# Another order of the seven block products and of the side jobs in a two-layer graph attention kernel

## The diff under test

The order of block products, of the copies and additions between them, and the jobs of the m phase at which the other steps stand are different. Two further differences: each tile has its own semaphore for its turn, so that a tile can be turned in the middle of the h phase (`late`), and the steps SA, SY of the first pair and SX, SL of the first pair stand in the h phase. The waits for the x loads are separate steps. In the one pass that makes the second layer's weights, the three stages lie in other row tiles.

```diff
-PRODUCTS = ((0, 2), (0, 5), (0, 1), (0, 3), (0, 6), (1, 2), (0, 7), (1, 4), (0, 4), (1, 5), (1, 1), (1, 3), (1, 6),
+PRODUCTS = ((0, 2), (0, 5), (0, 1), (0, 3), (1, 2), (0, 6), (1, 4), (0, 7), (1, 5), (0, 4), (1, 1), (1, 3), (1, 6),
             (1, 7))
...
+    return [*[("TX", t, 1) for t in turns], *only(early, ("EL",)), ("HP", 0, 2), ("HP", 0, 5), ("HK", 0, 5), ("S", 5),
+            ("UC", 0), ("U", 0), ("HP", 0, 1), ("UC", 1), ("HK", 0, 1), ("HA", 0, "d+b"), ("HH", 0, 11), ("HP", 0, 3),
+            *only(has_next, ("T", 0)), *only(early, ("YH", 0)), ("U", 1), ("EX",), ("HL", 0, 11), ("EM",),
+            ("HP", 1, 2), *only(early, ("YL", 0)), ("HP", 0, 6), ("HK", 0, 6), ("EP",), *only(has_next, ("TL", 0)),
+            ("HA", 0, "c+b"), ("HP", 1, 4), ("HK", 1, 4), ("HH", 0, 12), ("HL", 0, 12), *only(early, ("YH", 1), ("YL", 1)),
+            *only(has_next, ("adj",)), *only(norm, ("XL", 0, 1), ("XL", 1, 1)), ("HP", 0, 7), ("HA", 0, "t+b"),
+            ("HH", 0, 22), ("HL", 0, 22), *turn(3), ("ET",), ("HP", 1, 5), ("HK", 1, 5), *only(has_next, ("T", 3), ("TL", 3)),
+            ("HP", 0, 4), ("HH", 0, 21), ("HL", 0, 21), *turn(2), *only(has_next, ("T", 1)), ("HP", 1, 1), ("HK", 1, 1),
+            ("HA", 1, "d+b"), *only(has_next, ("TL", 1), ("SA", 0), ("T", 2)), ("HH", 1, 11), ("HL", 1, 11),
+            *only(has_next, ("TL", 2), ("SA", 1)), ("HP", 1, 3), ("HP", 1, 6), ("HK", 1, 6), ("HA", 1, "c+b"),
+            ("HH", 1, 12), ("HL", 1, 12), *only(has_next, ("SY", 0)), ("C", 0), ("HP", 1, 7), ("HA", 1, "t+b"),
+            ("HA", 1, "e+b"), ("HH", 1, 22), ("HL", 1, 22), ("HH", 1, 21), ("HL", 1, 21),
+            *only(has_next, ("SX", 0), ("SL", 0))]
...
-    extra = {0: [("C", 1), ("SY", 0), ("SX", 0), ("SA", 1), ("CE", 1), ("SL", 0)],
-             1: [("A",), ("F", 0), ("SY", 1), ("SX", 1)], 2: [], 3: [("C", 2), ("CE", 2)], 4: [("F", 1)], 5: [],
-             6: [("C", 3), ("CE", 3)], 7: [("F", 2)], 8: [("F", 3)], 9: [], 10: [], 11: []}
-    more = {1: [("SL", 1)]}
+    contexts = {0: [("C", 1), ("SY", 1), ("SX", 1), ("CE", 1), ("SL", 1)], 2: [("F", 0)], 3: [("C", 2), ("F", 1)],
+                4: [("A",)], 5: [("CE", 2)], 6: [("C", 3)], 7: [("CE", 3)], 8: [("F", 2)], 9: [("F", 3)]}
+    more = {}
     if norm:
-        more = {2: [("X", 0, 2), ("SL", 1)], 3: [("N", 0, 2)], 4: [("X", 1, 2)], 5: [("N", 1, 2), ("RL", 0)],
-                6: [("X", 2, 2)], 7: [("N", 2, 2), ("RL", 1)], 8: [("TX", 0, 2), ("X", 3, 2)],
-                9: [("N", 3, 2), ("RL", 2), ("TX", 1, 2), ("RL", 3)], 11: [("TX", 2, 2)]}
+        more = {1: [("X", 0, 2), ("X", 1, 2)], 2: [("N", 0, 2), ("N", 1, 2)], 3: [("XL", 2, 2), ("RL", 0)],
+                4: [("XL", 3, 2), ("RL", 1)], 6: [("X", 2, 2), ("N", 2, 2)], 7: [("X", 3, 2)], 8: [("N", 3, 2)],
+                9: [("RL", 2)], 10: [("RL", 3), ("TX", 0, 2), ("TX", 1, 2)]}
+        contexts[2] = more.pop(2) + contexts[2]
     elif kind == "plain":
-        more = {1: [("SL", 1)], 3: [("RL", 0), ("RL", 1)], 5: [("RL", 2), ("RL", 3)], 6: [("TX", 0, 2)], 7: [("TX", 1, 2)],
-                9: [("TX", 2, 2)], 10: [("TX", 3, 2)]}
+        more = {3: [("RL", 0), ("RL", 1)], 4: [("RL", 2), ("RL", 3)], 6: [("TX", 0, 2)], 10: [("TX", 1, 2), ("TX", 2, 2)],
+                11: [("TX", 3, 2)]}
...
-    return h_phase_steps(turns, True, norm, early) + [("SA", 0), ("CE", 0)] + m_phase_steps(extra)
+    extra = {k: contexts.get(k, []) + more.get(k, []) for k in range(K_SIDES)}
+    return h_phase_steps(turns, late, True, norm, early) + [("CE", 0)] + m_phase_steps(extra)
...
-            (*EARLY, True, iteration_steps((3,), "norm", True)),
-            (EARLY[1], half - 2, True, iteration_steps((3,), "norm")),
+            (*EARLY, True, iteration_steps((2,), (3,), "norm", True)),
+            (EARLY[1], half - 2, True, iteration_steps((2,), (3,), "norm")),
...
                         act.wait_ge(s_made, 8 * N + 4 * p + 2 * i + 2)
-                        wait_from(act, h_full, len(PRODUCTS) * N)
+                        if first >= 0:
+                            act.wait_ge(h_full, product_count(G, p, 7))
```

More of the change, by code:

```diff
@@ L84, in m_phase_steps, with h_phase_steps @@
     return steps
-def h_phase_steps(turns=(), has_next=True, norm=False, early=False):
+def h_phase_steps(turns=(), late=(), has_next=True, norm=False, early=False):
     def only(flag, *some):
         return list(some) if flag else []
[L92 to L103, removed]
@@ L106, with turn @@
-SPLIT_FIRST = {0: [("SY", 0), ("SX", 0)], 1: [("SY", 1), ("SX", 1)]}
-def iteration_steps(turns, kind, early=False):
+    def turn(*tiles):
+        return [("TX", t, 1) for t in tiles if t in late]
+    return [*[("TX", t, 1) for t in turns], *only(early, ("EL",)), ("HP", 0, 2), ("HP", 0, 5), ("HK", 0, 5), ("S", 5),
[11 more added lines that the diff above has]
+            *only(has_next, ("SX", 0), ("SL", 0))]
@@ L112, in iteration_steps @@
+def iteration_steps(turns, late, kind, early=False):
     if kind == "last":
-        return h_phase_steps((), False) + [("C", 1), ("CE", 0), ("C", 2), ("CE", 1), ("F", 0), ("C", 3), ("CE", 2),
-                                           ("F", 1), ("CE", 3), ("F", 2), ("F", 3)]
+        return h_phase_steps((), (), False) + [("C", 1), ("CE", 0), ("C", 2), ("CE", 1), ("F", 0), ("C", 3), ("CE", 2),
+                                               ("F", 1), ("CE", 3), ("F", 2), ("F", 3)]
     norm = kind == "norm"
-    extra = {0: [("C", 1), ("SY", 0), ("SX", 0), ("SA", 1), ("CE", 1), ("SL", 0)],
-             1: [("A",), ("F", 0), ("SY", 1), ("SX", 1)], 2: [], 3: [("C", 2), ("CE", 2)], 4: [("F", 1)], 5: [],
-             6: [("C", 3), ("CE", 3)], 7: [("F", 2)], 8: [("F", 3)], 9: [], 10: [], 11: []}
@@ L132, in iteration_steps @@
-    for k in range(K_SIDES):
-        extra[k] = extra[k] + more.get(k, [])
-    return h_phase_steps(turns, True, norm, early) + [("SA", 0), ("CE", 0)] + m_phase_steps(extra)
+        more = {1: [("RES",)], 2: [("WL", 0)], 3: [("WL", 1)], 4: [("WT", 0), ("WB", 0)], 5: [("WA", 0), ("WT", 1)],
+                6: [("WC", 0), ("RL", 0), ("RL", 1), ("WB", 1)], 7: [("WA", 1)], 8: [("WC", 1), ("WL", 2)],
+                10: [("WT", 2), ("WB", 2), ("WA", 2)], 11: [("WC", 2), ("RL", 2), ("RL", 3)]}
+    extra = {k: contexts.get(k, []) + more.get(k, []) for k in range(K_SIDES)}
@@ L142, in regions @@
     second = [("P", 2), ("P", 3), sides[1], sides[2]]
-    extra = {0: [("R", t) for t in T_ORDER], 1: [("X", 0, 2), ("A",), ("SA", 0)],
[5 rows of a table removed]
+    extra = {0: [("R", t) for t in T_ORDER], 1: [("X", 0, 2), ("A",), ("SA", 0), ("SA", 1)],
[6 rows of a table added]
     for k in range(9):
@@ L152, in regions @@
     at = early.index(("M", 0, 2, 4))
-    every = (0, 1, 2, 3)
     half = groups // 2
     return [(-1, 0, False, first + early[:at] + second + early[at:]),
-            (0, 1, False, iteration_steps(every, "norm")),
-            (*EARLY, True, iteration_steps((3,), "norm", True)),
-            (EARLY[1], half - 2, True, iteration_steps((3,), "norm")),
[L159 to L164, removed]
+            (0, 1, False, iteration_steps((0, 1), (2, 3), "norm")),
+            (*EARLY, True, iteration_steps((2,), (3,), "norm", True)),
+            (EARLY[1], half - 2, True, iteration_steps((2,), (3,), "norm")),
+            (half - 2, half - 1, False, iteration_steps((2,), (3,), "plain")),
+            (half - 1, half, False, iteration_steps((), (), "change")),
+            (half, half + 1, False, iteration_steps((0, 1), (2, 3), "plain")),
+            (half + 1, groups - 2, True, iteration_steps((), (), "plain")),
+            (groups - 2, groups - 1, False, iteration_steps((), (), "next")),
+            (groups - 1, groups, False, iteration_steps((), (), "last"))]
 def gnn_kernel(nc, x, adj, w_left, w_right, w_lin, b_lin, ln_a, ln_b, h1, adj_t, out):
@@ L261, in gnn_kernel @@
         h_loaded = [sem(f"h_loaded{i}") for i in range(TILES)]
-        h_turned = sem("h_turned")
+        h_turned = [sem(f"h_turned{i}") for i in range(TILES)]
         p_hi = sem("p_hi")
@@ L415, in norm_count @@
             return 32 * X + 16 * (t // 2) - 16
-        def turn_count(N, n):
-            return 4 * N + n - 4
         def split_count(N, t):
@@ L441, in w_rows @@
         def w_rows(j):
-            return 2 if j == 1 else 0
+            return 2 if j else 0
         def w_loads(fi, j):
-            return 16 * TURNS * 2 * (fi + 1 if j == 1 else 2 * fi + j // 2 + 1)
+            return 16 * TURNS * 2 * (2 * fi + j if j else fi + 1)
         def hl_half(p, c, part):
@@ L545, in walk @@
                             sp.dma_start(tile_rows(h0, X, t), row_slot(X, t)).then_inc(n_stored[t % 2], 16)
-                            if t in (1, 2):
-                                sp.wait_ge(n_stored[(t + 1) % 2], norm_count(X, t - 1))
-                                load_rows(X, t + 1)
                     if kind == "XL":
[L552 to L556, removed]
+                        t = step[1]
```

(17 more changed lines are left out.)

## What the kernel has to compute

```python
h = jnp.maximum(_layernorm(x, axis=-1), 0.0)
for l in range(2):
    m_left = jnp.einsum('bsh,oh->bso', h, W_left[l])
    m_right = jnp.einsum('bsh,oh->bso', h, W_right[l])
    u_left = jnp.einsum('bih,bjh->bij', h, m_left) / temper
    u_right = jnp.einsum('bih,bjh->bij', h, m_right) / temper
    u = u_left * adj_tri + u_left * diag_mask + u_right * jnp.swapaxes(adj_tri, 1, 2)
    delta_exp_u = jnp.exp(u) * adj
    attention = delta_exp_u / (jnp.sum(delta_exp_u, axis=2, keepdims=True) + 1e-10)
    h_lin = jnp.einsum('bsh,oh->bso', h, W_lin[l]) + b_lin[l]
    ctx = jnp.matmul(attention, h_lin)
    h = jax.nn.relu(_layer_norm(ctx, ln_a[l], ln_b[l]))
return x + h
```

## The kernel as it stood

| | us |
|---|---|
| median of three runs | 2991.56 |
| the profiled execution's own time | 2993.55 |
| its span | 2991.8 |
| PE busy | 2706.6 (90%) |
| PEld busy | 2380.1 (80%) |
| DVE busy | 1907.9 (64%) |
| ACT busy | 905.0 (30%) |
| POOL busy | 709.1 (24%) |
| a first-layer pass, from its first block product (1068.26) to that of the next (1163.54) | 95.3 |
| a second-layer pass, in the same way (1913.95 to 1999.47) | 85.5 |

### Profiler output for the unedited kernel

The page is one execution under the profiler, slowest core; times in us unless marked ns, Lnnn a source line. Parts: engine busy times, 40 slices in busy tenths (PEclk is TensorE's granted clock), DMA queues, the critical chain, the costliest instruction groups (busy, mean ns, idle before and its releaser), DMA issues.

```text
span 2991.8 us, 41662 instructions
## 1 busy us (share of the span) xinstructions
PE 2706.6 (90%) x13324; PEld 2380.1 (80%) x13324; DVE 1907.9 (64%) x3606; ACT 905.0 (30%) x1511; POOL 709.1 (24%) x641
## 2 busy tenths in 40 slices
PE   7788988899889988899898799999999999999997
PEld 6677877788777877788786788888888888888886
DVE  5555666566556655566556676666766666667666
ACT  4332333233322333233332223222222332222222
POOL 6212321233112221222113222112222211122220
PEclk9899999999999999999999899999999999999998
DMA  8577567766677556755568556666655556666542
GB/s 264 133 213 206 174 181 200 212 188 171 165 185 200 142 154 168 202 168 145 148 155 202 127 156 162 172 195 189 183 141 154 162 164 174 195 189 174 147 151 94
DMA packets 618392, 516.45 MB, mean 173 GB/s; under 512 B 508000, under 2 KB 526432, under 8 KB 618336
## 3 DMA queue, kind: packets, MB, share of 16 engines
q10 hardware_dynamic: 70976, 296.77, 32.2%
q1 hardware_dynamic: 547360, 218.96, 30.1%
HBM read 416.55 MB, written 94.90 MB: 171 GB/s over the span
## 4 chain that ended last, share of the span: by engine, by line
PE 39%; issue 36%; DVE 10%; POOL 9%; ACT 2%; SPq 2%; DMA 2%; POOLq 0%; DVEq 0%; ACTq 0%
PE pm L757 23%; PE pu L858 6%; PE pm L858 4%; POOL hs L718 4%; POOL rows L678 3%; PE pu L828 2%; SPq L484 2%; DVE mask L1134 2%; PE pc L858 2%; DVE side L1221 2%; PE pc L880 1%; DVE col L1225 1%; DVE side L1158 1%; POOL col L738 1%; DVE side L1231 1%
## 5 line engine op out<-in xcount | busy, mean ns | idle before, releaser
L757 PE MATMUL pm<-ht,wr 128*128 128x512 f32 (+1 forms) x6930 | 1661.3, 397 | 134.9 <-DVE gt L1055 131.5
L757 PEld LDWEIGHTS pm<-ht,wr 128*128 128x128 f32 x6930 | 1310.2, 191 | 424.1 <-DVE gt L1055 129.7
L678 POOL TENSOR_TENSOR rows<-rows 128x384 f32<-128x384 f32 x280 | 300.1, 1093 | 974.3 <-DVE ht L1055 939.1
L1055 DVE TENSOR_TENSOR gt<-pm,gt 128x512 fp32r<-128x512 f32 x384 | 262.8, 688 | 412.2 <-ACT gt L965 407.6
L965 ACT CAST gt<-pm 128x512 fp32r<-128x512 f32 x384 | 221.8, 583 | 945.1 <-PE pm L757 945.1
L858 PE MATMUL pm<-wl,hs 128*128 128x384 f32 x1152 | 248.6, 363 | 125.9 <-ACT side L996 125.9
L858 PEld LDWEIGHTS pm<-wl,hs 128*128 128x128 f32 x1152 | 217.8, 204 | 142.9 <-ACT side L996 142.8
L718 POOL TENSOR_TENSOR hs<-rows,hs 128x768 fp32r<-128x768 f32 x128 | 256.4, 2031 | 8.5 <-ACT hs L926 8.5
L689 POOL TENSOR_TENSOR col<-col,powers 128x1 f32<-128x1 f32 x128 | 73.4, 573 | 705.8 <-DVE col L1212 646.9
L1067 DVE STREAM_TRANSPOSE rows<-rows 128x768 f32<-128x768 f32 x124 | 120.3, 973 | 161.0 <-DMA rows<-h_dram 161.0
L828 PEld LDWEIGHTS pu<-gt,ht 128*128 128x128 f32 x1536 | 210.7, 195 | 9.6
(11 more groups left out here) (119 smaller groups left out, 2653.3 us busy)
## 6 DMA issues: line engine op xcount, KB each, us to landing
wr<-sides_split_dram ACTq DMA_DIRECT2D x372, 768.0 KB, 5.2
side<-in_x_dram SPq DMA_DIRECT2D x126, 384.0 KB, 6.0
h_dram<-side SPq DMA_DIRECT2D x124, 384.0 KB, 5.6
rows<-h_dram SPq DMA_DIRECT2D x496, 96.0 KB, 6.3
out_dram<-side SPq DMA_DIRECT2D x62, 384.0 KB, 6.1
sides_split_dram<-wr SPq DMA_DIRECT2D x12, 768.0 KB, 5.6
sides_split_dram<-gt SPq DMA_DIRECT2D x12, 768.0 KB, 3.3
rows<-in_L_gnn_W_lin_dram SPq DMA_DIRECT2D x48, 96.0 KB, 3.6
```

The source lines that it names most:

```text
L678: return nc.gpsimd.tensor_tensor(dst, a, b, op).then_inc(made, 1)
L757: last = nc.tensor.matmul(pm[:, k % M_BANKS, t0 * P:t1 * P], wr[:, k % RING, a, kc, :], ht[:, kc, t0:t1, b, :], start=(kc == 0 and n == 0) ...
L1055: return nc.vector.tensor_tensor(dst, src, hi.bitcast(F32), ALU.subtract)
```

## On the chip

Change in run time: -6.0%.

The kernel after takes 2813.48 us (2805.46 to 2814.83, four runs) against 2992.9 us for the kernel before on the same chip: a ratio of 0.9396, 95% interval 0.9368 to 0.9425, 179 us less. The profiled executions have spans of 2991.8 and 2803.7 us, 188.1 us apart; where the time went is read from these two.

What follows compares the result with a forecast made beforehand. TensorE, busy 90% of the span, was taken as the bound; 105 us from first-layer and 40 us from second-layer passes made 145 us, so 2991 - 145 gives about 2845 us, with 8 chances in 10 between 2800 and 2920 us.

Steps and rivals of the forecast that it cites:

- The first-layer passes: Waits before the last side product and block product six cost about 11 us a pass; two thirds return, 105 us over 14.
- The row loads can follow sooner: First layer: x loads and statistics come some jobs earlier, so row loads can too; VectorE stood 4.67 us for one.
- Masks and affine steps behind a low part with slack: Second layer: moving these VectorE steps behind such a low part removes most of TensorE's 1.99 us before the fifth side product.
- The independent products ahead of copy-bound ones: Second layer: an independent 1.7 us product ahead of each copy-bound block product fills TensorE's waits of 1.02 and 0.57 us.
- The second-layer sum: Of 3.6 us of TensorE waits in an 85.5 us second-layer pass, some 2.8 come back: 40 us over 14 passes.
- The feared way to a slower kernel: Tile 2's load still lands late and tile 3's stops VectorE mid-phase: 30 us lost, 3020 us; slower by over 0.5%: 0.07.

## Review

### Why the prediction was right in its sum and not in all its steps

Forecast were 145 us less, 2845 us; measured were 179 us less, 2813.48 us. The direction, the bound (TensorE, held up by low parts of side products and by copies of block products) and the range held. The main cause of the measured outcome is that VectorE no longer stands on the load of x ahead of a low part in the first layer: 13 ordinary first-layer passes went from 96.3 to 86.9 us each, 123.1 of the 188.1 us between the profiled spans. In these passes TensorE's waits before side products, 69.3 us in all, went to nothing, and those before block products fell from 67.2 to 46.5 us.

**The first-layer passes: right mechanism, size too small.** The step said that waits of 3.4 and 3.85 us in a pass of 95.3 us, with the slow matmuls behind them, cost about 11 us, and that two thirds (105 us over 14 passes) come back. What came back was 9.5 us a pass, 123 us over 13 passes. The pass that the prediction was read from was a mild one: over the 13 passes the wait before block product six, put at 3.85 us, was 5.0 us on average. The wait before the last side product (3.35 us on average) went altogether, and those of 0.3 to 2.7 us ahead of it too, which the sum had left out (25.7 us in the 13 passes). TensorE's idle time fell by 90.1 us over these passes and its busy time by 33.0 us, the latter because fewer matmuls ran at the lower clock. With the statistics, normalisation and loads of x put back (and the first two row loads by two and three jobs) the kernel took 2887.44 us and a wait of 2.4 to 3.8 us returned, in one pass behind statistics for which VectorE had stood 3.25 us for x; a first-layer pass then took 91.9 instead of 86.9 us, half of what the whole change gives there. With the row sums put back (beside contexts and masks) a first-layer pass took 95.3 instead of 92.9 us, so they have a share here too; by what way was not followed up.

**"The row loads can follow sooner": this step failed for the load that mattered.** Those of tiles 0 and 1 were issued sooner. That of tile 2, for which VectorE stands ahead of the score additions, went out 3.6 us before the end of the pass after the change and 4.8 us before it on average in the kernel before; the store of tile 3's result, whose affine step the change put one job later, now stands right ahead of it in the SP queue. Its rows were turned 7.7 us into the next pass on average instead of 5.4. Block product six still waits 2.9 us on average. With the affine steps at their former jobs the load went out 6.8 to 8.3 us before the end of the pass, and the wait was gone in 11 of 13 passes, though that kernel lost more elsewhere; that one affine step was not moved alone.

What keeps this wait short is the turn of tile 3 in mid phase: with it back at the start the wait was 5.6 us and the kernel took 2854.01 us. It also is what lets the x steps gain: put alone into the kernel before, they gave 2962.27 us, since the wait, with both turns ahead of the score additions, grew from 5.0 to 7.8 us.

**Masks and affine steps behind a low part with slack: this step was not what the outcome hung on.** The wait of 2.0 us before the fifth side product in the second layer was expected to go for that reason. With masks, affine steps and context sums at their former jobs it stayed away (second-layer passes of 82.4 us, as in the kernel after); with the row sums put back too it returned, and the pass took 85.3 us. The prediction had masks and an affine step stand ahead of the low part, and nothing on what made them long: GpSimd split the row sums at the same time, 2.62 us for an affine step that takes 1.01 us alone. The earlier row sums are enough to remove the wait; whether the moved masks and affine steps would be enough without them was not tried.

The affine steps matter in the first layer, and the prediction had no term for it. With masks, affine steps and context sums alone at their former jobs the kernel took 2894.98 us: the store of tile 1 was then issued behind a row load of 7.38 us, and VectorE stood 7.25 us for it. That is no gain over the kernel before, where this store also went out ahead of the row loads; it is what moving the row loads up would have cost without moving that affine step.

**The independent products ahead of copy-bound ones: right, but small.** They were to fill the waits of 1.02 and 0.57 us. In the kernel with the order alone changed these two became one of 0.32 us, with a new one of 0.35 to 0.56 us later, and the kernel took 2980.11 us, 16 us less than the kernel before measured beside it.

**The second-layer sum was nearly right, for a reason that was half wrong.** 40 us over 14 passes were expected; 13 passes gave 41.6 us. Of the 3.2 us a pass, 2.9 us are what the row sums cost when put back.

**Left out of the sum:** 23 us outside these passes, of which 15.2 us in the three passes around the second layer's weights. There the waits changed places: 13.67 us before block product six became 14.94 us before the first one. Which of the moved steps shortened this stretch was not tried.

The feared way to a slower kernel, tile 2's late load and a stalled turn in mid phase, was there in its first half only: tile 2's rows came later than before, yet with one turn instead of two ahead of the score additions TensorE's wait was shorter.

The parts do not add up. Taken from the ratios, putting back the x steps cost 73 us, the contexts and masks 77 us, the row sums on top of these 84 us, and the turn of tile 3 36 us, together 270 us, where the whole gain is 179 us. One reason is seen in the x steps alone: a wait that goes lets VectorE reach the next one earlier, and part of the gain comes back there. With contexts, masks and row sums back the kernel takes 2978.93 us, and all but 19 us of the gain is gone although x steps, turns and order are new.

### What to carry to other kernels

In a list that every engine walks in order, look at which waits on transfers stand ahead of the operation that the bound engine needs; move the wait, or start what it waits for earlier, and then check the next such wait on the same engine, for it can take the gain back (7.8 us on average in place of 5.0). Check the transfer queue's list in the same way: a store issued behind a long row load is late by the time of that issue (7.38 us), and a row load behind a store is late by the wait for what is stored (here 4.5 us, between the last store of normalised x and that of a result). Before a slow group of operations of VectorE is moved, look at what GpSimd does in the same microseconds: an addition of one column that takes 1.83 instead of 0.15 us is mostly a wait, and moving GpSimd's part may be the cure. And read a wait from all passes before pricing it: the one pass read here showed 3.85 us where the 13 ranged from 3.75 to 7.65.

### What the runs showed of the hardware that was not expected

The same wait does not always cost the same. The wait of 2.0 us before the fifth side product was followed by 36 matmuls in 8.46 us in one kernel and in 10.08 us in another. Windows over the start of these matmuls, the kernel before and then the one with contexts, masks and row sums back:

```profile
2047.23:2051.40 4.17, 4.17 (x18) 3.47 (x19) 2.57 (x6) 0.00 (x0) 0.00 (x0) 1.00 0.95 241
```

```profile
1950.31:1954.50 4.19, 4.19 (x11) 3.31 (x12) 2.54 (x6) 0.00 (x0) 0.00 (x0) 0.59 0.92 243
```

In the first the granted clock stays at 1.00, 2.4 GHz; in the second it is 0.59. In that second kernel passes of 84.3 and of about 85.9 us stand mixed, and so they do in the kernel with the order of products alone changed (84.7 and 86.3 us), while the kernel before shows 85.5 us in all but one of its 13. What decides between the two was not settled.
